# Macaron layer (feed-forward, attention, feed-forward): feed-forward rows transposed by DMA instead of TensorE, and the weight product moved to the start

## The diff under test

The rows of the two feed-forwards are no longer transposed by TensorE. ScalarE subtracts the mean and rounds to bf16 (`high`), VectorE makes the low part from the fp32 rows (`low`), both into an untransposed tile `nat`, and one DMA transpose on the SP queue writes both parts, 128 x 2048 bf16, into `th`. The scale 0.5/std, which `apply` used to put on the rows, is now put on the result in `ffn_out`. `trb` is gone from PSUM, and the accumulator and attention rings have four banks each instead of three. `weight` is loaded once; the second layout of its signs comes from eight DMA transposes. The output and value weights are loaded first; as each pair of 128-row pieces lands, `product_first` accumulates it into all eight banks at once (half of M), and the rest of M follows. F1 and the latents of tiles 0 to 3 are done ahead of block 0, where before tiles 2 and 3 came after its attention.

```diff
 def long_(j):
-    return nk(j) >= 6
+    return nk(j) >= 6 or j == 0
+def next_rows(i):
+    return () if i == 0 else (2 * i + 2, 2 * i + 3)
...
-        xh = sb("xh", [128, 2 * C], F32)
+        nat = sb("nat", [128, 2 * 2 * C], BF16)
...
-        accb = [... nc.psum_tensor(f"acc{k}", [128, 512], F32) for k in range(3)]
-        attb = [... nc.psum_tensor(f"att{k}", [128, 512], F32) for k in range(3)]
-        trb = _st.enter_context(nc.psum_tensor("trb", [128, 1024], F32))
+        accb = [... nc.psum_tensor(f"acc{k}", [128, 512], F32) for k in range(4)]
+        attb = [... nc.psum_tensor(f"att{k}", [128, 512], F32) for k in range(4)]
...
 # TensorE
-            def transposes(key):
-                n = TR[key]
-                e.wait_ge(s_xh, n + 1)
-                ...
-                for ic in range(NCH):
-                    ins = e.transpose(trb[:, ic * 128:(ic + 1) * 128],
-                                      xht(n)[:, ic * 128:(ic + 1) * 128], ident[:, :])
-                ins.then_inc(s_tr, 1)
             def ffn_half(kind, g, h):
                 ...
                 if h == 0:
-                    e.wait_ge(s_lo, n + 1)
+                    wait_transposed(e, n)
...
+            def product_first():
+                for jc in range(NCH):
+                    e.wait_ge(s_wl, 2 * jc + 2)
+                    for n in range(8):
+                        ct, h = n // 2, n % 2
+                        for i, (vl, ol) in enumerate(((0, 0), (0, 1), (1, 0))):
+                            ins = e.matmul(first_bank[n], wvp(vl, jc)[:, ct * 128:(ct + 1) * 128],
+                                           wop(ol, jc)[:, h * 512:(h + 1) * 512],
+                                           start=(jc == 0 and i == 0),
+                                           stop=(jc == NCH - 1 and i == 2))
+                        if jc == NCH - 1:
+                            ins.then_inc(s_mp, 1)
...
-            transposes(("F1", 0))
-            transposes(("F1", 1))
-            for g in range(2):
-                for h in range(2):
-                    ffn_half("F1", g, h)
-            basis()
-            latents(0)
-            latents(1)
+            product_first()
+            ...          # product_half(4, 0) to product_half(6, 1)
+            basis()
+            product_half(7, 0)
+            product_half(7, 1)
+            bias_row()
+            ffn_half("F1", 0, 0)
+            ffn_half("F1", 0, 1)
+            ffn_half("F1", 1, 0)
+            ffn_half("F1", 1, 1)
+            basis_signed()
+            latents(0)
+            latents(1)
+            ffn_half("F1", 2, 0)
+            ffn_half("F1", 2, 1)
+            latents(2)
             latents_transposed(0)
             bound_rows(0)
+            ffn_half("F1", 3, 0)
             bound_all(0)
             scores(0, 0)
-            transposes(("F1", 2))
+            ffn_half("F1", 3, 1)
+            latents(3)
...
 # VectorE
-            def apply(key):
-                ...
-                e.tensor_scalar(xht(n), xt(g), mean(k, g), rs[k][:, g % 4:g % 4 + 1],
-                                ALU.subtract, ALU.mult).then_inc(s_xh, 1)
             def low(key):
                 ...
-                e.tensor_sub(tht(n, 1), trb[:, :], tht(n, 0)).then_inc(s_lo, 1)
+                e.scalar_tensor_tensor(natt(n, 1), xt(g), mean(k, g), natt(n, 0),
+                                       ALU.subtract, ALU.subtract).then_inc(s_lo, 1)
             def ffn_out(kind, g, h):
                 ...
+                if h == 0:
+                    recip(k, g)
+                    e.wait_ge(s_rs[k], g + 1)
-                e.scalar_tensor_tensor(xt(g, h), accp(key)[:, 0:512], 0.5, xt(g, h),
+                e.scalar_tensor_tensor(xt(g, h), accp(key)[:, 0:512], rs[k][:, g % 4:g % 4 + 1],
...
 # ScalarE
             def high(key):
-                if n >= 3:
-                    e.wait_ge(s_acc, last_of_tr(n - 3) + 1)
-                e.wait_ge(s_tr, n + 1)
-                e.activation(tht(n, 0), trb[:, :], AF.Copy).then_inc(s_hi, 1)
+                e.wait_ge(s_nm[k], g + 1)
+                if n >= 2:
+                    wait_transposed(e, n - 2)
+                e.activation(natt(n, 0), xt(g), AF.Identity, bias=nm[k][:, g % 4:g % 4 + 1]
+                             ).then_inc(s_hi, 1)
...
 # SP queue
+            def transpose(key):
+                n = TR[key]
+                if n >= 3:
+                    e.wait_ge(s_acc, last_of_tr(n - 3) + 1)
+                e.wait_ge(s_lo, n + 1)
+                e.dma_start_transpose(
+                    th[:, (n % 3) * 2 * C:(n % 3 + 1) * 2 * C].rearrange("p (a r) -> p a r", r=128),
+                    nat[:, (n % 2) * 2 * C:(n % 2 + 1) * 2 * C]).then_inc(d_tr[n % 3], 16)
...
+            for w in range(24):
+                chunk(w)
+            for g in range(4):
+                load(g)
+            transpose(("F1", 0))
+            transpose(("F1", 1))
+            e.wait_ge(s_sgn, NCH)
+            sn = e_sb[:, :].rearrange("p (oc i) -> p oc i", oc=NCH)
+            for ic in range(NCH):
+                e.dma_start_transpose(sn[:, :, ic * 128:(ic + 1) * 128],
+                                      swt[:, ic * C:(ic + 1) * C]).then_inc(d_sn, 16)
+            transpose(("F1", 2))
...
+            for i in range(NBLK + 1):
+                if 1 <= i < NBLK - 1:
+                    transpose(("F1", 2 * i + 3))
+                if i >= 1:
+                    transpose(("F2", 2 * i - 2))
+                    transpose(("F2", 2 * i - 1))
+                if i + 2 < NBLK:
+                    transpose(("F1", 2 * i + 4))
+                if i >= 1:
+                    for g in (2 * i - 2, 2 * i - 1):
+                        ...
+                        e.dma_start(y_out[g * 128:(g + 1) * 128, :], xt(g)).then_inc(d_y[g % XR], 16)
+                        if g + XR < NG:
+                            load(g + XR)
```

More of the change, by code:

```diff
@@ L53, in order_tables @@
     tr, acc, att = [], [], []
-    tr += [("F1", 0), ("F1", 1)]
-    acc += [("F1", 0, 0), ("F1", 0, 1), ("F1", 1, 0), ("F1", 1, 1), ("WB",), ("G", 0), ("G", 1),
-            ("LAT", 0), ("LAT", 1)]
+    tr += [("F1", 0), ("F1", 1), ("F1", 2), ("F1", 3)]
+    acc += [("M", ct, h) for ct in range(4, 7) for h in range(2)] + [("WB",)]
+    acc += [("M", 7, 0), ("M", 7, 1), ("BV", 0), ("BV", 1)]
+    acc += [("F1", 0, 0), ("F1", 0, 1), ("F1", 1, 0), ("F1", 1, 1), ("G", 0), ("G", 1),
+            ("LAT", 0), ("LAT", 1), ("F1", 2, 0), ("F1", 2, 1), ("LAT", 2),
+            ("F1", 3, 0), ("F1", 3, 1), ("LAT", 3)]
     att += [("LT", 0), ("CT", 0), ("CB", 0)] + [("S", 0, 0)]
-    tr += [("F1", 2)]
     for i in range(NBLK + 1):
@@ L62, in order_tables @@
         if i + 1 < NBLK:
-            tr += [("F1", 2 * i + 3)]
-            for g in (2 * i + 2, 2 * i + 3):
+            tr += [("F1", g) for g in next_rows(i)[1:]]
+            for g in next_rows(i):
                 acc += [("F1", g, 0), ("F1", g, 1), ("LAT", g)]
-        if i == 0:
-            acc += [("M", ct, h) for ct in range(NCH) for h in range(2)] + [("BV", 0), ("BV", 1)]
         if i >= 1:
@@ L144, in build_program @@
         rs = [sb("rs0", [128, 4], F32), sb("rs1", [128, 16], F32), sb("rs2", [128, 4], F32)]
-        nm = sb("nm", [128, 4], F32)
+        nm = [sb(f"nm{k}", [128, 4], F32) for k in range(3)]
         rz = sb("rz", [128, 4], F32)
@@ L149, in build_program @@
         epsc = sb("epsc", [128, 1], F32)
+        eps4 = sb("eps4", [128, 1], F32)
         bvcol = sb("bvcol", [128, NCH], F32)
         wbm = sb("wbm", [R, 2], F32)
-        accb = [_st.enter_context(nc.psum_tensor(f"acc{k}", [128, 512], F32)) for k in range(3)]
-        attb = [_st.enter_context(nc.psum_tensor(f"att{k}", [128, 512], F32)) for k in range(3)]
-        trb = _st.enter_context(nc.psum_tensor("trb", [128, 1024], F32))
+        accb = [_st.enter_context(nc.psum_tensor(f"acc{k}", [128, 512], F32)) for k in range(4)]
+        attb = [_st.enter_context(nc.psum_tensor(f"att{k}", [128, 512], F32)) for k in range(4)]
         def sem(name):
@@ L161, in build_program @@
         d_y = [sem(f"d_y{k}") for k in range(XR)]
-        d_st = [sem(f"d_st{k}") for k in range(5)]
+        d_st = [sem(f"d_st{k}") for k in range(9)]
         d_id = sem("d_id")
@@ L167, in build_program @@
         d_bo = sem("d_bo")
-        s_tr = sem("s_tr")
+        d_tr = [sem(f"d_tr{k}") for k in range(3)]
+        d_sn = sem("d_sn")
         s_acc = sem("s_acc")
@@ L179, in build_program @@
         s_rs = [sem(f"s_rs{k}") for k in range(3)]
-        s_nm = sem("s_nm")
+        s_nm = [sem(f"s_nm{k}") for k in range(3)]
         s_xch = sem("s_xch")
@@ L269, in build_program @@
                xr[:, 4 * C:5 * C], xr[:, 5 * C:6 * C], xr[:, 6 * C:7 * C]]
-        slot_of = [w % 5 if w < 16 else 2 + w % 3 for w in range(32)]
-        turn_of = [slot_of[:w].count(slot_of[w]) for w in range(32)]
+        stg += [e_sb[:, 2 * C * k:2 * C * (k + 1)].bitcast(F32) for k in range(4)]
```

(217 more changed lines are left out.)

248 lines of the change are left out of this document (96 added, 152 removed).

## What the kernel has to compute

```python
# x: (32, 2048, 1024) fp32; weight (1024, 1024); W_v, W_o (1024, 1024); W_basis (64, 1024)
def ffn(x):                       # weight replaced by its sign
    return einsum('bsi,oi->bso', x, sign(weight))

def attn(h):
    latent = h @ W_basis.T        # R = 64, used as query and as key
    v = h @ W_v.T + b_v           # 16 heads of 64
    s = causal(latent @ latent.T / sqrt(64))
    y = softmax(s) @ v            # one attention matrix for all heads
    return y @ W_o.T + b_o

x = x + 0.5 * ffn(layernorm(x))
x = x + attn(layernorm(x))
x = x + 0.5 * ffn(layernorm(x))
```

## The kernel as it stood

| | |
|---|---|
| time, three runs | 2850.58, 2874.31 (median), 3389.25 us |
| time of the profiled execution | 2850.41 us |
| its span, slowest core | 2848.9 us (cores 2841.3 to 2848.9 us) |
| mean granted TensorE clock | 0.983 to 0.987 |
| TensorE busy | 2748.6 us, 96% of the span |
| VectorE / ScalarE / GpSimd busy | 1375.6 / 720.0 / 335.0 us |
| TensorE's share of the chain that ended last | 95%, of which the transposes (L323) 4% |
| moved by DMA | 87.32 MB, mean 31 GB/s |

### One profiled run, no edit

The page is one execution under the profiler, slowest core; times in us unless marked ns, Lnnn a source line. Parts: engine busy times, 40 slices in busy tenths (PEclk is TensorE's granted clock), DMA queues, the critical chain, the costliest instruction groups (busy, mean ns, idle before and its releaser), DMA issues.

```text
span 2848.9 us, 47128 instructions; the slowest of 8 cores (2841.3 to 2848.9 us)
## 1 busy us (share of the span) xinstructions
PE 2748.6 (96%) x17548; PEld 1666.2 (58%) x17548; DVE 1375.6 (48%) x2804; ACT 720.0 (25%) x1414; POOL 335.0 (12%) x329
## 2 busy tenths in 40 slices
PE   5599999999999999999999999999999999999998
PEld 3245566567655555666565556665674556656764
DVE  4615544554355555543545554545435554455332
ACT  4312222222222222212312222223212222222120
POOL 0002111111100111101200110111101001111110
PEclk8699999999999999999999999999999999999999
DMA  5300000000000000000000000000000000000000
GB/s 175 96 23 1 31 31 30 31 1 31 31 30 30 31 31 23 9 31 30 31 1 30 31 30 30 31 30 31 1 30 30 30 31 31 31 31 1 23 16 30
DMA packets 23778, 87.32 MB, mean 31 GB/s; under 512 B 2753, under 2 KB 3009, under 8 KB 23554
## 3 DMA queue, kind: packets, MB, share of 16 engines
q1 hardware_dynamic: 22466, 81.80, 8.2%
q10 hardware_dynamic: 1088, 2.49, 0.3%
HBM read 50.73 MB, written 33.55 MB: 30 GB/s over the span
## 4 chain that ended last, share of the span: by engine, by line
PE 95%; DVE 2%; issue 1%; DMA 1%; ACT 1%; DVEq 0%; ACTq 0%; SPq 0%
PE acc L337 31%; PE att L408 25%; PE acc L434 23%; PE trb L323 4%; PE acc L473 3%; PE att L393 2%; PE att L391 2%; PE acc L347 2%; PE acc L350 1%; DMA ml<-wb_n 0%; DMA xr<-wo_t 0%; PE att L418 0%; DVE th L610 0%; PE att L371 0%; PE att L362 0%
## 5 line engine op out<-in xcount | busy, mean ns | idle before, releaser
L337 PE MATMUL acc<-swt,th 128*128 128x512 bf16 x4096 | 921.0, 382 | 18.9 <-DVE th L610 15.8
L408 PE MATMUL att<-e_sb,xc 128*128 128x256 bf16 (+1 forms) x6912 | 726.6, 267 | 8.0 <-DVE zt L727 5.5
L408 PEld LDWEIGHTS att<-e_sb,xc 128*128 128x128 bf16 x6912 | 650.1, 98 | 87.9 <-issue 10.3
L337 PEld LDWEIGHTS acc<-swt,th 128*128 128x128 bf16 x4096 | 396.7, 99 | 484.6 <-issue 36.4
L434 PE MATMUL acc<-mh,zt 128*128 128x512 bf16 x2048 | 625.6, 380 | 0.6 <-DVE ml L840 0.6
L434 PE MATMUL acc<-ml,zt 128*128 128x512 bf16 x1024 | 388.5, 379 | 0.0
L727 DVE TENSOR_TENSOR zt<-att,zt 128x256 bf16<-128x256 f32 x256 | 107.3, 424 | 563.6 <-ACT zt L961 563.1
L1127 POOL TENSOR_TENSOR xr<-xr,bvc 128x1024 f32<-128x1024 f32 x64 | 150.8, 2358 | 1686.2 <-DVE xc L660 1534.1
L434 PEld LDWEIGHTS acc<-mh,zt 128*128 128x128 bf16 x2048 | 203.1, 99 | 235.1 <-issue 1.8
L616 DVE SCALAR_TENSOR_TENSOR xr<-acc,xr 128x512 f32<-128x512 f32 x256 | 175.3, 687 | 240.9 <-PE acc L337 240.8
L961 ACT ACTIVATE zt<-att 128x256 bf16<-128x256 f32 x256 | 96.7, 382 | 697.9 <-PE att L408 697.1
(11 more groups left out here) (97 smaller groups left out, 1662.9 us busy)
## 6 DMA issues: line engine op xcount, KB each, us to landing
y_out<-xr SPq DMA_DIRECT2D x64, 512.0 KB, 2.6
xr<-x_in SPq DMA_DIRECT2D x60, 512.0 KB, 3.4
xr<-wo_t SPq DMA_DIRECT2D x8, 512.0 KB, 4.3
xr<-wv_n SPq DMA_DIRECT2D x8, 512.0 KB, 3.7
xr<-w_n SPq DMA_DIRECT2D x5, 512.0 KB, 5.7
xr<-x_in ACTq DMA_DIRECT2D x4, 512.0 KB, 13.5
zt<-w_t SPq DMA_DIRECT2D x4, 512.0 KB, 8.1
xr<-w_t SPq DMA_DIRECT2D x4, 512.0 KB, 13.2
```

Of the source, the lines that this page charges most:

```text
L337: ins = e.matmul(accp(key)[:, 0:512], tht(n, lo)[:, ic * 128:(ic + 1) * 128], swt[:, ic * C + h * 512:ic * C + (h + 1) * 512], start=(lo = ...
L408: ins = e.matmul(attp(key)[:, o:W], xct(base + k, xl)[:, c * 128:(c + 1) * 128], ek(k, el, o), start=(k == 0 and i == 0), stop=(k == nk(j) ...
```

## Timing with the edit

The kernel now needs 6.3% less time.

| | before | after |
|---|---|---|
| median of the runs | 2864.04 us | 2802.59 us |
| lowest run | 2850.58 us | 2678.58 us |
| span of the profiled execution | 2848.9 us | 2678.1 us |
| mean granted TensorE clock, by core | 0.983 to 0.987 | 0.992 to 0.995 |

The ratio after to before is 0.9369, 95% interval [0.9269, 0.9469]. The median of after is taken over four runs, in two of which one die ran at a lower clock; the ratio and all that follows, the experiments too, leave such runs out (2678.58 and 2679.67 us stay for after).

The account below looks back on a forecast made before the run. It took TensorE (96% busy) to bound the kernel behind its first tenth, and inputs at the start. Sum: 2850 - 113 (transposes) - 50 (start) + 8 (DMA transposes and tail) = 2695 us, range 2655 to 2750.

Parts of the forecast that it names:

- The transposes' own time: Feed-forward tiles: all 128 groups of eight fp32 TensorE transposes leave, 0.88 us each, 113 us gained, all on the path.
- The price of a DMA transpose: 512 KB SBUF to SBUF, unpriced; nearest plain transfers 2.6 to 3.4 us; at up to twice that it fits in a block.
- the second tile of the short blocks: Its transpose starts near the attention's end and must end within one 7 us feed-forward, queued behind a store and a load.
- 5 us for the short blocks: Charge of 5 us in all for DMA transposes, after noting that only the short blocks have little slack.
- 3 for the tail: Charge of about 3 us added to the time at the kernel's end.
- the gain at the start: First 300 us: TensorE idles 71.5 us; feeding 24 matmuls per arriving weight pair gives back about 50 us.
- paid in both: Kernel start: TensorE's slow clock costs the same before and after the change, so no gain was counted.
- The 20 us kept: Kernel start: about 20 us of TensorE idle time stays, for the first weight pair, its split and a few handovers.

## Looking back

### Why the prediction was right in direction and size, and where its terms were off

**Main cause.** TensorE bounds this kernel, and the change takes 1024 fp32 transposes out of its program. With eight such transposes put back ahead of each of the 128 feed-forward tiles, and nothing else, the changed kernel took 2781 us instead of 2679: 102 of the 171 us that it gained. The start, up to the projection of block 0, gave 57.5 of the 171 us, of which the transposes put back took 2.6 at the clock of the change. The other 13 us lie behind the start: 6 are waits for the DMA that the put-back transposes filled, and some 7 were not tried by themselves. The forecast was 2695 us, within 2655 to 2750; measured were 2679 us.

**The transposes' own time.** They were priced at 0.88 us for a group of eight, by how much earlier the next matmul could have started, and 128 x 0.88 = 113 us. Behind the start the span shrank by 113.3 us, and TensorE's busy time there by 111.6 us. Put back alone they cost 102 us on the slowest core (107 us in the median of the cores); another 6 us of them hid in waits for the DMA. So the price was about right, by what the slowest core shows a little high. That the sum meets the 113.3 us so closely is partly luck: four of the 128 groups stood in the start, and 124 x 0.88 is 109 us. The busy figure of the profile, 137.7 us, would have been too high: it counts pipelined matmuls that overlap.

**Little else moved in the blocks.** With three banks in each ring instead of four the kernel took 2681 us, and the stretch behind the start was 2512.3 us against 2512.2. The idle time of TensorE behind the start was 31.1 us before and 29.3 us after. The lighter work of VectorE was not tried by itself. With the transposes put back the stretch took 2612.5 us against 2625.6 before, so it and all else that differs there came to 13 us together.

**The price of a DMA transpose.** No row of before had it, and the forecast bounded it by plain transfers of the same size, 2.6 to 3.4 us, and up to twice that. It is 4.4 us from issue to landing. Done twice, the transposes made the kernel 46 us longer, not 563: the same eight of 128 places waited, for 36.3 us more, and the clock cost the rest. The forecast said that only the second tile of the short blocks and the tail have little slack, and that is where all eight waits are. It charged 5 us for the short blocks and 3 for the tail. The short blocks cost nothing new: seven waits of 2.0 us, as there were seven of 2.1 us for VectorE. At the tail the last rows wait 6.8 us, where before they had waited 2.1 + 2.6 us for the same step, and the last 64 matmuls take 16.9 instead of 15.2 us at a lower clock: some 4 us for the 3 charged.

**The step that failed: the size and the make-up of the gain at the start.** It was put at 50 us, all of it idle time (71.5 us in the first 300, of which 20 should stay), and the slow clock was said to be "paid in both". Measured by the start of block 0's projection it was 57.5 us, of another make-up:

- Idle time gave 37.5 us (69.2 to 31.7 us), not 50. The 20 us kept were too few: the first pair of weights is awaited for 13.2 us, and block 0's attention waits 11.7 and 3.8 us on VectorE, which was not foreseen. About half of the 11.7 us is VectorE's order, the norm work ahead of the evictions: with tile 3's norm moved behind them the wait was 5.7 us.
- The clock was not paid in both. Before, TensorE got the lower clock while it was fed three matmuls at a time (0.54 and 0.50 between 100 and 140 us). After, it ran at 1.00 from 20 to 120 us, with 2.2 us of waiting in them. Over the start the granted clock rose from 0.83 to 0.94, and 20 us of busy time went; the transposes of four tiles are 6.9 us of it, most of them at the lower clock. The Trainium skill, in "TensorE: Matmul & The Clock Gate", section "What's actually happening", says that "the default state is throttled, and activity releases the throttle"; by that rule a start that keeps TensorE fed gains more than its waits. The trace agrees: of the change's first matmuls twelve took 4.99 us, and the twelve behind them 2.75 us. (The profile's first recorded change of the clock is at 17.7 us; ahead of it the rows print 1.00, and only the durations show the lower level.)

**What made the start shorter.** With each arriving pair fed to one bank of the eight, and the other seven filled when all pairs were there, loads and order of stages unchanged, the kernel took 2702 us: 21 to 23 of the 57.5 us are the feed of 24 matmuls for each pair. Of the 34 to 36 us that are left, 3 to 7 are the transposes that stood there (2.6 us put back, 6.9 us of busy time before), and the rest is put down to the order of loads and stages. Of the old order's waits these are gone: 14.5 us for the identity matrix behind the first rows, 6.4 us in the chain of the first latents, and the lower clock around them (0.57 between 60 and 80 us). This part was read from the traces and not tried by itself.

### What to carry to other kernels

When one engine is busy nearly all the time (here 96%), price a piece of work on it by how much earlier the next instruction could start, and move it to an engine or a queue that is idle, even a slower one: 4.4 us of a DMA queue replaced 0.88 us of TensorE and cost nothing where the rows were needed later. Look for the few places where the moved work is wanted at once; they alone pay, here 8 of 128. While inputs arrive, accumulate each piece into all the banks that can use it: that saves the waits and keeps the clock up.

### What the runs showed of the hardware that was not expected

**A DMA transpose uses the engines in small packets.** The first DMA queue moved 148.92 MB in 296,576 packets after, against 81.80 MB in 22,466 before: 67.1 MB more in 274,110 packets, some 245 bytes each in the mean. By the profile's shares of engine time the extra bytes took 0.233 x 2678 - 0.082 x 2849 = 390 us of all sixteen engines, an estimated 172 GB/s, where the queue before came to 81.8 MB in 234 us, 350 GB/s. The line of the first queue in the page of before:

```profile
q1 hardware_dynamic: 22466, 81.80, 8.2%
```

The Trainium skill, in "Advanced Engine Details and Errata", section "X-Bar Transpose (TRN2)", says that transpose DMAs are as fast as regular ones. Here, from SBUF to SBUF, they took by this estimate twice the engine time for a byte, and 4.4 us to land against 2.7 to 3.6 us; the measurement decides.

**GpSimd held up small VectorE instructions.** In block 0 of after two VectorE operations on 128x128 elements took 2.37 and 2.25 us. Operations of the same shapes took 0.27 and 0.35 us before. The timeline of VectorE before, then those of VectorE and of GpSimd after:

```profile
72.56 0.27 DVE L717 TENSOR_SCALAR e_sb<-e,rs 128x128 bf16<-128x128 f32 x1
72.94 0.35 DVE L721 SCALAR_TENSOR_TENSOR e_sb<-e,rs,e_sb 128x128 bf16<-128x128 f32 x1
...
141.64 2.37 DVE L729 TENSOR_SCALAR e_sb<-e,rs 128x128 bf16<-128x128 f32 x1
144.11 2.25 DVE L733 SCALAR_TENSOR_TENSOR e_sb<-e,rs,e_sb 128x128 bf16<-128x128 f32 x1
...
141.39 4.82 POOL L1157 TENSOR_TENSOR xr<-xr,bvc 128x1024 f32<-128x1024 f32 x2
```

Both run beside the two bias additions of GpSimd, which start as the attention weights are being made; before, GpSimd was idle beside these two operations. All eight cores show it, with 2.36 to 2.37 and 2.25 to 2.26 us. The 3.8 us for which TensorE waits there are of this size. The Trainium skill, in "SBUF — State Buffer", section "Terms", describes a pair of ports for which VectorE and GpSimd compete: one instruction holds it to its end, and the other is blocked. The two durations, of 2.3 us like one bias addition (4.82 us for two), agree with it; that it is the ports was not tried.
